# A pairwise bilinear kernel: an earlier third split, zeros for the matmul engine in the head, an earlier weight piece, and two input tiles loaded seven rows at a time

**Profile.** How to read it: one execution, slowest core, us unless ns; L and a number is a source line. 1 busy time by engine, 2 the same in 40 slices (tenths; PEclk the granted TensorE clock), 3 DMA queues, 4 the chain that set the end, 5 groups by cost and what they waited for, 6 DMA issues and landing times.

```text
span 246.6 us, 3909 instructions
## 1 busy us (share of the span) xinstructions
PE 212.6 (86%) x1300; PEld 170.5 (69%) x1324; DVE 167.7 (68%) x329; ACT 144.0 (58%) x238; POOL 184.9 (75%) x164
## 2 busy tenths in 40 slices
PE   7699799989898989999999989898999999999000
PEld 2577677878686868777777868686868777787000
DVE  5877976767685876768686768586776768678200
ACT  4679784756666566566574765666566566453000
POOL 7004999797997979797979798897979797857200
PEclk9679999999999999999999999999999999999655
DMA  6799998999999799999999999999999999999991
GB/s 230 257 374 371 358 345 333 407 364 415 419 413 410 326 414 397 413 396 464 395 427 420 440 418 432 414 426 416 428 426 426 426 427 408 389 453 399 456 397 65
DMA packets 15192, 96.12 MB, mean 390 GB/s; under 512 B 2117, under 2 KB 3141, under 8 KB 11589
## 3 DMA queue, kind: packets, MB, share of 16 engines
q1 hardware_dynamic: 14901, 95.57, 95.1%
q10 hardware_dynamic: 272, 0.31, 0.4%
HBM read 10.61 MB, written 85.20 MB: 389 GB/s over the span
## 4 chain that ended last, share of the span: by engine, by line
PE 52%; POOL 20%; issue 9%; ACT 8%; DMA 3%; POOLq 1%; SPq 1%; DVE 0%
PE slot L526 23%; PE slot L518 17%; POOL out_sb L279 13%; PE turned L510 10%; POOL x_parts L269 7%; ACT t_sb L351 6%; PE slot L556 2%; DMA b_sb<-in_L_rec_b_dram 2%; DMA bias_rows<-b_parts 1%; ACT W_stack L323 1%; POOLq L126 1%; SPq L217 1%; ACT x_stack L343 0%; ACT x_stack L318 0%; DVE b_parts L446 0%
## 5 line engine op out<-in xcount | busy, mean ns | idle before, releaser
L439 DVE TENSOR_TENSOR out_sb<-slot,x_sb 128x544 f32<-128x544 f32 (+18 forms) x306 | 153.2, 555 | 58.8 <-PE slot L526 55.7
L279 POOL TENSOR_TENSOR out_sb<-t_sb,x_sb 128x768 f32<-128x768 f32 (+3 forms) x94 | 119.9, 1298 | 30.7 <-ACT t_sb L351 28.3
L526 PE MATMUL slot<-W_stack,x_stack 128*128 128x512 f32 (+15 forms) x560 | 141.1, 363 | 0.0
L510 PE MATMUL turned<-ident_r,x_parts 128*128 128x128 f32 x400 | 102.5, 329 | 11.9 <-POOL x_parts L269 5.8
L518 PE MATMUL slot<-bias_rows,ones 128*128 128x512 bf16 (+1 forms) x312 | 105.3, 384 | 2.6 <-DVE out_sb L439 1.1
L526 PEld LDWEIGHTS slot<-W_stack,x_stack 128*128 128x128 f32 x560 | 97.9, 193 | 12.1
L343 ACT ACTIVATE x_stack<-turned 128x512 fp32r<-128x512 f32 (+1 forms) x112 | 60.0, 551 | 53.5 <-PE turned L510 53.4
L510 PEld LDWEIGHTS turned<-ident_r,x_parts 128*128 128x128 f32 x400 | 75.4, 196 | 20.1 <-ACT x_stack L343 17.2
L269 POOL TENSOR_TENSOR x_parts<-x_sb,x_parts 128x448 fp32r<-128x448 f32 (+2 forms) x60 | 62.8, 1058 | 13.3 <-ACT x_parts L335 13.3
L351 ACT ACTIVATE t_sb<-slot 128x1024 f32<-128x1024 f32 x47 | 48.2, 1026 | 24.0 <-PE slot L526 22.2
L518 PEld LDWEIGHTS slot<-bias_rows,ones 128*128 128x128 bf16 x336 | 31.1, 97 | 20.7 <-issue 1.4
(11 more groups left out here) (19 smaller groups left out, 10.9 us busy)
## 6 DMA issues: line engine op xcount, KB each, us to landing
out_dram<-out_sb SPq DMA_DIRECT2D x12, 2816.0 KB, 13.0
out_dram<-out_sb SPq DMA_DIRECT2D x13, 1504.0 KB, 12.8
out_dram<-out_sb SPq DMA_DIRECT2D x13, 880.0 KB, 14.5
x_sb<-in_r_x_dram SPq DMA_DIRECT2D x16, 416.0 KB, 7.9
out_dram<-out_sb SPq DMA_DIRECT2D x3, 1280.0 KB, 6.8
out_dram<-out_sb SPq DMA_DIRECT2D x3, 720.0 KB, 5.8
out_sb<-in_L_rec_W_dram SPq DMA_DIRECT2D x4, 512.0 KB, 5.8
out_dram<-out_sb SPq DMA_DIRECT2D x3, 576.0 KB, 6.8
```

Source lines behind the costliest of these rows:

```text
L279: last = nc.gpsimd.tensor_tensor(out_sb[t % 2][:, a:a + w], t_sb[n % 2][:, at:at + w], x_sb[t % RING][:, i + 1:F, :].rearrange("p f d -> p ...
L439: last = nc.vector.tensor_tensor(out_sb[t % 2][:, a:a + w], slot[use_of(t, u) % SLOTS][:, at:at + w], x_sb[t % RING][:, i + 1:F, :].rearra ...
L510: done = nc.tensor.matmul(turned[j % T_BANKS][:, at:at + P], x_parts[t % 2][:, i, :, :].rearrange("p r d -> p (r d)"), ident_r[:, :], star ...
L526: done = nc.tensor.matmul(slot[use_of(t, u) % SLOTS][:, a:z], x_stack[t % 2][:, place[i] * P:(place[i] + 1) * P], W_stack[:, unit_at[u] + ...
```

**Timings so far.**

| | before |
|---|---|
| time, median of 3 | 248.38 us (248.22 to 249.24) |
| the profiled execution's own time | 248.54 us |
| its span | 246.6 us |
| TensorE busy | 212.6 us (86%) |
| GpSimd busy | 184.9 us (75%) |
| VectorE busy | 167.7 us (68%) |
| ScalarE busy | 144.0 us (58%) |
| DMA over the span | 96.12 MB, mean 390 GB/s |
| first store of the output issued | 14.86 us |
| last matmul stretch with work | ends by 230 us |
| one tile in the middle (from one chain step to its like) | 13.25 us |

**Computes.**

```python
# x (2048, 26, 32), W (325, 32, 32), b (325, 32), all f32; i < j run over the 325 pairs of 26 fields
v_i = x[:, i_idx, :]
v_j = x[:, j_idx, :]
t = jnp.einsum('bpd,ped->bpe', v_i, W) + b[None, :, :]
return t * v_j                       # (2048, 325, 32) f32: 85.2 MB
```

**Modification.**

- The ring of x gets two tiles, 10 and 14, in 19 DMAs instead of one: 18 of seven rows each (rows n, n + 18, n + 36, ...) and one of the last two rows. Waits on x count these DMAs.
- TensorE multiplies zeros 16 times instead of 12 at the start, once more after the first group of turns, and five times after the second.
- W's fifth piece (512 KB) is issued ahead of the wait for the bias parts, not behind the three bias DMAs.
- In each tile from 1 on, ScalarE and GpSimd do the third piece of the next tile's split ahead of their work for unit 1, not behind it.

```diff
-    WARM_UP = 12
+    WARM_UP = 16
+
+    SEVENS, SEVEN_STEP = (10, 14), P // 7
+    def x_rows(t):
+
+        if t not in SEVENS:
+            return [(0, P, 1)]
+        return [(n, 7 * SEVEN_STEP, SEVEN_STEP) for n in range(SEVEN_STEP)] + [(7 * SEVEN_STEP, P, 1)]
+
+    def x_there(t):
+
+        return 16 * sum(len(x_rows(n)) for n in range(t % RING, t + 1, RING))
...
         def load_x(eng, t):
-            eng.dma_start(x_sb[t % RING][:, :, :], x[t * P:(t + 1) * P, :, :]).then_inc(x_in[t % RING], 16)
+            for lo, hi, step in x_rows(t):
+                eng.dma_start(x_sb[t % RING][lo:hi:step, :, :],
+                              x[t * P + lo:t * P + hi:step, :, :]).then_inc(x_in[t % RING], 16)
...
             load_w(sp, 3)
+            load_w(sp, 4)
             sp.wait_ge(bias_zero, 1)
             for part, done in enumerate((1, 3, 4)):
                 sp.wait_ge(b_split, done)
                 sp.dma_start(bias_rows[part:part + 3 * GROUPS - 2:3, :], b_parts[:, part, :]).then_inc(bias_in, 16)
-            load_w(sp, 4)
             load_pack(sp, 1)
...
                 x_low(t + 1, 1)
+                x_low(t + 1, 2)
                 multiply(t, 1)
-                x_low(t + 1, 2)
                 x_low(t + 1, 3)
...
                 x_high(t + 1, 1)
+                x_high(t + 1, 2)
                 x_empty(t, 4)
                 copy(t, 1)
-                x_high(t + 1, 2)
                 x_empty(t, 5)
...
+            warm_up(WARM_UP)
             pe.wait_ge(ident_set, 3)
...
             turns(0)
+            warm_up(1)
             turns(1)
+            warm_up(5)
             pe.wait_ge(ones_set, 3)
             pe.wait_ge(bias_in, 3 * 16)
             first(0)
```

More of the change, by code:

```diff
@@ L296, in _ @@
             for t in range(1, TILES):
-                pool.wait_ge(x_in[t % RING], 16 * (t // RING + 1))
+                pool.wait_ge(x_in[t % RING], x_there(t))
                 x_low(t + 1, 1)
+                x_low(t + 1, 2)
                 multiply(t, 1)
-                x_low(t + 1, 2)
                 x_low(t + 1, 3)
@@ L330, in x_high @@
                 if p == 0:
-                    act.wait_ge(x_in[t % RING], 16 * (t // RING + 1))
+                    act.wait_ge(x_in[t % RING], x_there(t))
                 if t >= 2:
@@ L479, in _ @@
             for t in range(1, TILES):
-                dve.wait_ge(x_in[t % RING], 16 * (t // RING + 1))
+                dve.wait_ge(x_in[t % RING], x_there(t))
                 for u in range(NU):
@@ L487, in _, with warm_up @@
             pe.wait_ge(warm_set, 1)
-            for n in range(WARM_UP):
-                nc.tensor.matmul(slot[0][:, 0:BANK], warm[:, 0:P], warm[:, :], start=True, stop=True)
+            def warm_up(n):
+                for _ in range(n):
+                    nc.tensor.matmul(slot[0][:, 0:BANK], warm[:, 0:P], warm[:, :], start=True, stop=True)
+            warm_up(WARM_UP)
             pe.wait_ge(ident_set, 3)
```

**Forecast.** The prediction took the DMA engines to set the end. From 248.4 us it subtracted 1.7 us for the seven-row loads and 1.0 us for the head, making 245.7 us; it predicted 245.8 us, range 243.9 to 248.4.

**Outcome.** Change in run time: +2.5%.

The changed kernel takes 254.7 us (median of 4 runs, 253.75 to 258.46) against 248.3 us before: a ratio of 1.025, 95% interval 1.021 to 1.029. It is slower by 6.4 us, where 2.6 us less was forecast. The profiled execution took 254.7 us, with a span of 253.1 us. Every ratio in this document leaves out the executions that ran over 1.5% above the fastest of their kernel (here 258.46 us), while the medians count them.

A forecast was written before the change was run, and what follows sets the result against it.

The forecast's parts named there:

- the end is set by the DMA engines: End of the kernel: compute is over by 230 us, and the last 5 to 6 us belong to a few lagging engines.
- The failed step: Seven-row loads of two x tiles, acting on the end: a net 1.5 to 2 us sooner, summed as 1.7 us.
- engines that lag relieved of bytes: End: nine engines lose nearly two tiles of x, about 2.1 us; seven get about 2.6 us more, ending near 243.5.
- The head: Start, 7.35 to 11 us: zeros keep TensorE's clock up, W's fifth piece fills idle DMA time; 1.0 us at the end.
- the earlier third piece of the split: Compute tiles: it cuts TensorE's 5.8 us of waits for GpSimd's split, but only lengthens the DMA queue: 0.
- The strongest way to the other side: End: laggards among the seven engines getting more finish 2.6 us later, less 1 us of head: 250.0 us; slower given 0.10.

**Why the prediction was wrong.**

The main cause of the measured outcome: SyncE issues every load and store after the head in one queue, and one more DMA costs it about a microsecond. Two tiles in 19 DMAs each kept it 18.0 and 19.3 us, the finished stores stood behind them, and the DMA engines, which set the end, stood idle for about 10 us. With the two loads whole again and the rest of the change kept the kernel took 248.17 us for 254.7 us; with 19 DMAs of sixteen rows for each of these tiles, all engines equally loaded, 254.3 us (253.1 us without the slowest of its four runs); with the seven-row loads alone in the kernel before, 258.4 us for 248.1 us.

- That the end is set by the DMA engines was right. Compute was over at 232.3 us and the DMA engines worked until 253 us. This is also why most of the idle DMA time in the middle was not made up.
- The failed step: the prediction gave the seven-row loads -1.7 us. It costed them in bytes for each DMA engine (2.1 us less for nine, 2.6 us more for seven), and the time to issue 38 DMAs instead of two was not in the sum. It could have been taken from the trace before, where SyncE needed 1.07 to 1.87 us, mostly 1.2, for a single load of x from 60 us on. That makes an estimate of 19 x 1.2 = 23 us against a tile of 13.25 us and a DMA queue that was only about 13 us deep (a 2816 KB store landed 13.0 us after its issue). The term is about +6.5 us (254.7 for 248.17 us) in place of -1.7 us.
- The gain ascribed to them, engines that lag relieved of bytes, was not seen. With the same seven-row DMAs spread over three tiles the time was 250.8 us, for 248.2 us with whole tiles. The DMA share of the last 10 us did rise, to 0.57 there and 0.61 in the changed kernel from 0.21 with whole tiles, but it was 0.62 in the one trace with the sixteen-row DMAs, which relieve no engine. The Trainium skill, "DMA: Bandwidth & Descriptors", section "Why a DMA increments its semaphore by 16 and not by 1", says that a DMA issued from SyncE runs on the largest number of engines up to 16 that divides the slowest dimension of both sides, and on the lowest-numbered ones; by it seven rows go to engines 0 to 6 always. The same section says that each engine that takes part in a DMA ends it with a small write to the semaphore. The number of engines in this trace agrees: the packets under 512 B are 2341 for 2117, and the 224 more are 36 x 7 + 2 x 2 for the 38 DMAs less 2 x 16 for the two that they replace. Which seven engines, and which engine ends last, no run here names, so whether the idea could work where issuing is free stays open.
- The head, forecast at -1.0 us for its zeros and the earlier fifth piece of W together, gave -0.5 us (247.65 us with these two alone, for 248.16 us). The forecast was right in its mechanism for the zeros and wrong for W. Zeros alone gave 246.68 us (-1.5 us, clock at 1.00 from 8.7 to 11 us where it had been 0.50). The piece of W ahead of the bias DMAs was counted as a gain since it fills idle DMA time, but that idle time was in the way of nothing: the path ran through the bias rows, whose DMAs were issued no later and landed later. With the piece early TensorE began on them at 10.4 to 11.5 us in five kernels, with it late at 9.5 to 9.7 us in three. Its cost at the end is 1.0 us (247.65 for 246.68 us). That the 512 KB ahead of them in the engines' queues are what delays them follows from the order of issue, and is not shown engine by engine.
- That the earlier third piece of the split is worth nothing was right. The tile of compute fell from 13.25 to 12.15 us (the same matmul of two tiles at 53.39 and 65.55 us), and the time did not fall (248.17 us with it, 247.65 us without). The stores waited longer in the queue instead: with whole tiles of x a 2816 KB store landed 17.2 us after its issue for 13.0 us.
- The strongest way to the other side was named as laggards among the seven engines that get more bytes, at 250.0 us. The kernel was slower, but by another mechanism: nineteen DMAs a tile that load all sixteen engines evenly cost nearly as much (+5 us for +6.4 us).

Why 10 us of idle DMA time cost 6.5 us and not 10: one engine ends late anyway, and time that the other fifteen lose while it still has work is free. With whole tiles of x most engines were done by about 238 us, and about one of sixteen worked on to the end at 246.3 us (DMA share 0.06 and less from 242 us). The shares add up. Over the last 10 us of the span, with whole tiles and then with the change:

```profile
236.30:246.30 10.00, 0.00 (x0) 0.00 (x0) 0.00 (x0) 0.00 (x0) 0.00 (x0) 0.50 0.21 87
```

```profile
243.10:253.10 10.00, 0.00 (x0) 0.00 (x0) 0.00 (x0) 0.00 (x0) 0.00 (x0) 0.50 0.61 256
```

The end has 10 x 0.40 = 4 us less of idle time, and 10 - 4 = 6 us is near the 6.8 us between the two spans. In the kernel before, the end has less to give: its last 10 us go from 0.47 to 0.63 with the seven-row loads alone. That makes 1.6 us against 10.6 us of idle time, 9.0 us for a span that was 9.5 us longer, so the same loads cost more there. That it is the lagging engine that catches up in the holes is argued from the shares; no engine was followed.

**What to carry to other kernels.**

A DMA has two prices: bytes on the DMA engines, and time of the queue that issues it (about 1 us for each of the 38 loads here). Before one transfer is cut into many, multiply their number by the issue time that the trace shows for a single one, and compare it with the depth of the work queued in front: if it is more, the engines run dry, however few the bytes. And in a queue that works in order, fill idle DMA time only with what doesn't stand ahead of the small transfer that the first compute waits for.

**What was not expected of the hardware.**

- Issuing one load took SyncE 0.39 to 0.47 us at the start of the kernel. A seven-row load mostly took 1.26 to 1.33 us while the DMA engines had much queued, and 0.69 us from 153.5 us on, as their share fell (0.78 at 154 to 156 us, 0.16 at 158 to 160 us). Pieces of the chain after, start and time taken:

```profile
144.61 1.27 SPq L199
145.93 1.28 SPq L199
...
155.01 0.69 SPq L199
155.75 0.69 SPq L199
```

  So this burst was issued slowest while the queue in front was full, and still at 0.7 us a DMA when the engines had hardly anything to do; 23 KB for each 0.7 us is 33 GB/s, the order of the 27 to 60 GB/s in the hole.
- One engine of the sixteen sets the end, by the share: 0.08 and 0.07 at 243 to 244 and 244 to 245 us before (one of sixteen is 0.06), 0.05 over the last 3.6 us, 0.03 over the last 2.2 us with whole tiles and the rest of the change, though the other engines finished about 3 us sooner there.
